# A recurrence after a transformer block on one core: a 19th buffer slot, 16 recomputed steps, three slots loaded earlier, and other engines for five small pieces of work

## What was changed

- SLOTS goes from 18 to 19. The new slot has no room of its own: its w_x half is `ln0_rows`, its x_prime half is the weights (`mats`), so V is copied to `bn_parts` by ScalarE (`V_T`) and `wf`, `wfs_T` move there.
- `REDO` is `range(SLOTS, 51, 2)`: steps 19, 21, ..., 49 (16) instead of 18, 20, ..., 50 (17).
- Slots 10 to 12 are loaded by `load_early`, behind the stores of the last tile, and the arena's tiles are laid out for that. Slots 13 to 17, then slot 18, are loaded after the statistics.
- Step 0 is stored in two halves, each after its own sum.
- The kept copies of the warm state are made by ScalarE in four redone steps instead of by four TensorE matmuls in steps 6 to 9.
- The second half of step 61's sum is done by a TensorE copy to PSUM and a VectorE add instead of by GpSimd.

```diff
-    AHEAD = 10
-    SLOTS = 18
+    AHEAD, EARLY = 10, 3
+    SLOTS = 19
     REDO = list(range(SLOTS, L - TAIL, 2))
...
-        late_wx, late_diag, late_row, late_mm = [xn, xg], [u, gate], [p_u, p_t1], [p_hc, p_hb]
+        late_wx, late_diag, late_row, late_mm = [hid[2], hid[3]], recep, [p_u, p_t1], [p_hc, p_hb]
...
         def wx_step(s):
-            return tail[:, (s - L + TAIL) * NC:(s - L + TAIL + 1) * NC] if s >= L - TAIL else slot(s)[:, 0:NC]
+            if s >= L - TAIL:
+                return tail[:, (s - L + TAIL) * NC:(s - L + TAIL + 1) * NC]
+            return ln0_rows[:, :] if s % SLOTS == SLOTS - 1 else slot(s)[:, 0:NC]
 
         def xp_step(s):
-            return slot(s)[:, NC:2 * NC]
+            return mats[:, :] if s % SLOTS == SLOTS - 1 else slot(s)[:, NC:2 * NC]
...
-        wf, wfs_T = (value_T[:, k * C:(k + 1) * C] for k in range(2))
+        V_T, wf, wfs_T = (bn_parts[:, k * C:(k + 1) * C] for k in range(3))
...
+            def load_early(s):
+
+                for k in range(TPS):
+                    sp.wait_ge(wx_stored[k], 16 * (s + 1))
+                    sp.wait_ge(xp_stored[k], 16 * (s + 1))
+                if s == AHEAD:
+                    sp.wait_ge(xn_ok, NT)
+                    sp.wait_ge(xt_ok, NT)
+                elif s == AHEAD + 1:
+                    sp.wait_ge(u_ok, NT)
+                    sp.wait_ge(t1_tr, NT)
+                else:
+                    sp.wait_ge(u_tr, NT)
+                    sp.wait_ge(t0_ok, NT)
+                    sp.wait_ge(att_mm, NT)
+                load_wx(s)
+                load_xp(s)
...
+            for s in range(AHEAD, AHEAD + EARLY):
+                load_early(s)
             for s in range((NT + 11 - 1 - 10 - 3 + 1) // TPS, L):
                 load_tail(s)
...
             sp.wait_ge(bn_ok, NT)
-            for s in range(AHEAD, SLOTS):
+            sp.wait_ge(wf_ok, 1)
+            sp.wait_ge(wf_turned, 2)
+            for s in range(AHEAD + EARLY, SLOTS - 1):
                 load_wx(s)
                 load_xp(s)
+            load_xp(SLOTS - 1)
+            sp.wait_ge(rse_split, TPS)
+            load_wx(SLOTS - 1)
             for s in list(range(L - 4)) + [L - 2, L - 4, L - 1, L - 3]:
                 if s == L - 1:
-                    sp.wait_ge(added_dve, TPS + 1)
+                    sp.wait_ge(added_dve, TPS + 2)
                     sp.wait_ge(end_act, G + 1)
                 elif s == L - 2:
                     sp.wait_ge(added_dve, TPS)
+                elif s == L - 3:
+                    sp.wait_ge(added_dve, TPS + 1)
+                    sp.wait_ge(added, TPS * s + 1)
                 else:
-                    sp.wait_ge(added, TPS * (s + 1))
-                sp.dma_start(columns(out, s), xp_step(s)).then_inc(out_done[s % 4], 16)
+                    sp.wait_ge(added, TPS * (s + 1) if s else 1)
+                if s == 0:
+                    half = [ap[:, 0:N] for ap in (columns(out, s), xp_step(s))]
+                    sp.dma_start(*half).then_inc(out_done[s % 3], 16)
+                    sp.wait_ge(added, TPS)
+                    half = [ap[:, N:2 * N] for ap in (columns(out, s), xp_step(s))]
+                    sp.dma_start(*half).then_inc(out_done[s % 3], 16)
+                else:
+                    sp.dma_start(columns(out, s), xp_step(s)).then_inc(out_done[s % 3], 16)
...
+            pe.wait_ge(wf_ok, 1)
             pe.wait_ge(bn_ok, NT)
...
-                    if s == KEEP + g:
-                        pe.matmul(warm_kept[g], ident[:, :], warm_y[g], start=True, stop=True)
...
+            pe.matmul(banks[6][:, :], ident[:, :], wx_step(L - 3)[:, N:2 * N], start=True, stop=True).then_inc(end_mm, 1)
             pe.wait_ge(y_ok[0], WARM + L)
             pe.wait_ge(y_ok[1], WARM + L)
-            pe.matmul(banks[6][:, :], ident[:, :], wx_step(L - 1)[:, 0:N], start=True, stop=True).then_inc(end_mm, 1)
+            pe.wait_ge(added_dve, 1)
+            pe.matmul(banks[4][:, :], ident[:, :], wx_step(L - 1)[:, 0:N], start=True, stop=True).then_inc(end_mm, 1)
...
+            last_sum(L - 3, 1, banks[6], 3)
-            last_sum(L - 1, 0, banks[6], 3)
+            last_sum(L - 1, 0, banks[4], 4)
...
+            act.wait_ge(bn_dve, 1)
+            act.activation(V_T, V_in, ACT.Copy).then_inc(wf_ok, 1)
...
                     if s in REDO:
                         act.wait_ge(z_mm[g], WARM + s)
+                        if s == REDO[1 + g]:
+                            act.activation(warm_kept[g], warm_y[g], ACT.Copy)
...
-                for t in range(TPS):
+                for t in range(1 if s == L - 3 else TPS):
```

More of the change, by code:

```diff
@@ L68, in metaformer_kernel @@
         wf_T = sb("wf_T", C)
-        value_T = sb("value_T", HB * C)
-        small_T = sb("small_T", 4 * C)
-        out_T, rec_T, ffn_T, V_T = (small_T[:, k * C:(k + 1) * C] for k in range(4))
+        assert NC == 2 * N == (HB + 4) * C
+        mats = sb("mats", (HB + 4) * C)
+        value_T, small_T = mats[:, 0:HB * C], mats[:, HB * C:]
+        out_T, rec_T, ffn_T, V_in = (small_T[:, k * C:(k + 1) * C] for k in range(4))
         y2_hi, y2_lo = sb("y2_hi", N, f32r), sb("y2_lo", N, f32r)
@@ L76, in metaformer_kernel @@
         ahead = sb("ahead", AHEAD * 2 * NC)
-        arena = sb("arena", (SLOTS - AHEAD) * 2 * NC)
+        arena = sb("arena", (SLOTS - 1 - AHEAD) * 2 * NC)
         arena_at = [0]
@@ L90, in metaformer_kernel @@
         x_tok, x_ch = tile(2), tile(2)
-        (xn,), (xg,), (u,) = (tile() for _ in range(3))
         t0, t1 = tile(2), tile(2)
-        (gate,), (y2,) = (tile() for _ in range(2))
+        (xn,), (xg,), (u,), (gate,), (y2,) = (tile() for _ in range(5))
         rs_bc = wide(2)
@@ L100, in metaformer_kernel @@
         wx = tile(2)
-        assert arena_at[0] * N <= (SLOTS - AHEAD) * 2 * NC
+        assert arena_at[0] * N <= (SLOTS - 1 - AHEAD) * 2 * NC
         key_raw, key_wT, key_g = hid[3], hid[1], hid[2]
@@ L160, in metaformer_kernel @@
         late_first, late_diag_ok, late_row_mm, late_wx_ok = (sem(n) for n in ("late_first", "late_diag_ok", "late_row_mm", "late_wx_ok"))
-        wx_in, xp_in, out_done = sems("wx_in", SLOTS), sems("xp_in", SLOTS), sems("out_done", 4)
+        wx_in, xp_in, out_done = sems("wx_in", SLOTS), sems("xp_in", SLOTS), sems("out_done", 3)
         z_mm, pre_ok, y_ok = sems("z_mm", G), sems("pre_ok", G), sems("y_ok", G)
@@ L168, in metaformer_kernel @@
             sem(n) for n in ("added", "compared", "agreed", "flag_mm", "flag_ok"))
-        seq_in, seq_out, seq_free, seq_z, seq_pre, seq_y, seq_add, seq_zero = (
-            sem(n) for n in ("seq_in", "seq_out", "seq_free", "seq_z", "seq_pre", "seq_y", "seq_add", "seq_zero"))
+        seq_in, seq_out, seq_free, seq_z, seq_pre, seq_y, seq_add = (
+            sem(n) for n in ("seq_in", "seq_out", "seq_free", "seq_z", "seq_pre", "seq_y", "seq_add"))
         LAG = 10
@@ L248, in wx_step @@
         def wx_step(s):
-            return tail[:, (s - L + TAIL) * NC:(s - L + TAIL + 1) * NC] if s >= L - TAIL else slot(s)[:, 0:NC]
+            if s >= L - TAIL:
+                return tail[:, (s - L + TAIL) * NC:(s - L + TAIL + 1) * NC]
+            return ln0_rows[:, :] if s % SLOTS == SLOTS - 1 else slot(s)[:, 0:NC]
         def xp_step(s):
-            return slot(s)[:, NC:2 * NC]
+            return mats[:, :] if s % SLOTS == SLOTS - 1 else slot(s)[:, NC:2 * NC]
         RP = SQ + len(REDO)
-        wf, wfs_T = (value_T[:, k * C:(k + 1) * C] for k in range(2))
+        V_T, wf, wfs_T = (bn_parts[:, k * C:(k + 1) * C] for k in range(3))
+        assert 4 * C <= 6 * BN_EARLY - 3
         rse_rows = [ln0_rows[0:RP, t * N:(t + 1) * N] for t in range(TPS)]
@@ L262, in rse_spread @@
             return bank[:, g * CH % N:g * CH % N + CH]
-        KEEP = 6
         warm_kept = [banks[g][:, CH:2 * CH] for g in range(G)]
@@ L390, in _ @@
                 if e >= 0 and e + SLOTS < L:
-                    sp.wait_ge(out_done[e % 4], 16 * (e // 4 + 1))
+                    sp.wait_ge(out_done[e % 3], 16 * (len(range(e % 3, e + 1, 3)) + (e % 3 == 0)))
                     load_xp(e + SLOTS)
-            for s in out_done:
-                sp.wait_ge(s, 16 * (L // 4))
+            for k in range(3):
+                sp.wait_ge(out_done[k], 16 * (len(range(k, L, 3)) + (k == 0)))
             sp.wait_ge(flag_ok, 1)
@@ L524, in _ @@
             pe.wait_ge(stats_ok["e"], NT)
-            pe.matmul(banks[6][:, 0:1], V_T, neg_half[:, 0:1], start=True, stop=True).then_inc(wf_turned, 1)
+            pe.matmul(banks[6][:, 0:1], V_in, neg_half[:, 0:1], start=True, stop=True).then_inc(wf_turned, 1)
             def v_y(g, y):
                 pe.matmul(banks[g][:, 0:CH], V_T, y, start=True, stop=True).then_inc(z_mm[g], 1)
+            pe.wait_ge(wf_ok, 1)
             pe.wait_ge(bn_ok, NT)
@@ L587, in _ @@
             with pe.If_eq(ok, 0):
-                pe.wait_ge(seq_zero, 1)
+                pe.wait_ge(added_dve, TPS + 3)
```

(7 more changed lines are left out.)

## The computation

```python
# x: (4, 128, 128, 128) float32
x = x + block(ln_c(x))            # token-wise: ln0, ln1, gate, W_out, ln2, whiten, key/value/recep
t = to_tokens(x)                  # (4, 16384, 128)
h = ln_t(t)
Wx = h @ W.T                      # then batch norm over all 65536 rows
Wx = (Wx - mean) * rsqrt(var + 1e-5) * gamma + beta
def step(y, wx):                  # a scan along the sequence
    y = sigmoid(wx + y @ V.T)
    return y, y
out = from_tokens(t + scan(step, 0, Wx))
```

## Baseline

| | before |
|---|---|
| median of 3 runs | 1516.85 us (1515.47 to 1518.12) |
| the profiled execution | 1517.26 us, its span 1515.5 us |
| TensorE, VectorE, ScalarE, GpSimd busy | 98%, 88%, 88%, 75% |
| HBM read, written | 194.98 MB, 101.20 MB |
| phase 2, first warm-up state to the end | 1322.9 to 1515.5 us |

### Its profile

One profiled execution on the slowest core, in us unless ns is written; L12 is line 12 of the kernel. 1 busy time (PEld: TensorE's weight loads), 2 busy tenths in 40 slices (PEclk: granted clock), 3 DMA queues, 4 the chain that ended last, 5 costly groups with the idle time before them and its releaser, 6 DMA issues.

```text
span 1515.5 us, 33261 instructions
## 1 busy us (share of the span) xinstructions
PE 1478.8 (98%) x6561; PEld 1020.0 (67%) x6561; DVE 1339.7 (88%) x5709; ACT 1340.6 (88%) x2750; POOL 1134.0 (75%) x1070
## 2 busy tenths in 40 slices
PE   4999999999999999999999999999999999899998
PEld 3666666666666666666666666666666666477775
DVE  5899999999999999999999999999999997686457
ACT  4999999999999999999999999999999997586557
POOL 7777777777777777777777777777777775359888
PEclk6999999999999999999999999999999999999999
DMA  3354545555555554455544555666666654699999
GB/s 107 129 157 168 163 152 153 157 166 164 148 157 156 166 165 151 156 154 165 164 152 157 155 163 179 203 207 210 214 222 183 188 182 155 187 356 419 419 413 368
DMA packets 126949, 296.73 MB, mean 196 GB/s; under 512 B 21620, under 2 KB 21748, under 8 KB 126904
## 3 DMA queue, kind: packets, MB, share of 16 engines
q1 hardware_dynamic: 126184, 295.39, 59.0%
q10 hardware_dynamic: 720, 0.86, 0.2%
HBM read 194.98 MB, written 101.20 MB: 195 GB/s over the span
## 4 chain that ended last, share of the span: by engine, by line
PE 94%; DVE 2%; DMA 1%; POOL 1%; issue 1%; ACT 1%; ACTq 0%; SPq 0%; DVEq 0%; POOLq 0%
PE bank L439 29%; PE bank L418 11%; PE bank L423 10%; PE bank L425 10%; PE bank L424 10%; PE bank L430 7%; PE bank L494 7%; PE bank L529 6%; PE bank L558 2%; PE bank L559 2%; DVE bank L781 1%; PE bank L541 1%; DMA arena<-in_whiten 0%; ACT arena L903 0%; DMA arena<-rs_rows 0%
## 5 line engine op out<-in xcount | busy, mean ns | idle before, releaser
L439 PE MATMUL bank<-arena,value_T 128*128 128x512 f32 x1024 | 481.5, 592 | 0.4 <-DVE arena L735 0.4
L1062 POOL TENSOR_TENSOR arena<-arena,ln_rows 128x512 f32<-128x512 f32 x128 | 165.0, 1289 | 231.1 <-ACT arena L903 231.1
L600 DVE BATCH_NORM_STATS2 st<-arena 128x6 f32<-128x128 f32 x1536 | 317.1, 273 | 12.5 <-POOL arena L1065 5.9
L423 PE MATMUL bank<-y_hi,key_lo 128*128 128x512 f32 x512 | 323.7, 632 | 0.0
L439 PEld LDWEIGHTS bank<-arena,value_T 128*128 128x128 f32 x1024 | 183.9, 190 | 134.0 <-issue 122.6
L418 PE MATMUL bank<-ident,arena 128*128 128x128 f32 x1536 | 233.2, 275 | 10.3 <-ACT arena L910 7.7
L1023 POOL TENSOR_TENSOR rs_b<-veps_b,neg_half 128x8 f32<-128x8 f32 x130 | 214.2, 1648 | 10.2
L903 ACT ACTIVATE arena<-arena,shift,rs_a 128x128 f32<-128x128 f32 x512 | 209.9, 483 | 12.7 <-DVE shift L664 10.3
L418 PEld LDWEIGHTS bank<-ident,arena 128*128 128x128 f32 x1536 | 187.9, 142 | 47.8 <-ACT arena L910 14.7
L910 ACT ACTIVATE arena<-arena,shift,rs_a 128x128 f32<-128x128 f32 x512 | 210.1, 483 | 1.8 <-DVE shift L680 1.8
L1047 POOL TENSOR_TENSOR rs_a<-veps_a,neg_half 128x8 f32<-128x8 f32 x121 | 198.3, 1638 | 13.8 <-POOL veps_a L1043 6.6
(11 more groups left out here) (180 smaller groups left out, 3055.4 us busy)
## 6 DMA issues: line engine op xcount, KB each, us to landing
arena<-rs_rows SPq DMA_DIRECT2D x130, 512.0 KB, 4.9
arena<-in_x_t SPq DMA_DIRECT2D x128, 256.0 KB, 4.8
arena<-in_x_c SPq DMA_DIRECT2D x128, 256.0 KB, 5.2
x_prime<-arena SPq DMA_DIRECT2D x128, 256.0 KB, 2.0
w_x<-arena SPq DMA_DIRECT2D x128, 256.0 KB, 5.0
ahead<-x_prime SPq DMA_DIRECT2D x40, 512.0 KB, 6.4
out<-ahead SPq DMA_DIRECT2D x40, 512.0 KB, 7.3
arena<-x_prime SPq DMA_DIRECT2D x24, 512.0 KB, 8.1
```

What stands on the lines that cost most here:

```text
L423: pe.matmul(bank, lo, m_hi, start=True, stop=False)
L439: return pe.matmul(p_kv[:, :], value_T[:, j * C:(j + 1) * C], hid[j], start=(j == 0), stop=(j == HB - 1))
L600: s_ = dve.bn_stats(st[k][:, 6 * j:6 * j + 6], tile[:, j * C:(j + 1) * C])
```

## Forecast, written ahead of the run

TensorE was taken as the bound, the DMA close behind. Matmuls 1.85 + redone step 2.5 - VectorE's pace 0.2 + last store 0.4 = 4.5 us, so 1516.85 - 4.5 = 1512.3 us, range 1509.3 to 1515.3.

## Measured

Run time stayed within half a per cent, down by 0.16%.

| | before | changed |
|---|---|---|
| median, 20 runs each | 1516.14 us (1514.93 to 1518.12) | 1514.22 us (1511.99 to 1515.30) |
| ratio of the times | | 0.9984, 95% interval 0.9978 to 0.9991 |
| the profiled execution | 1517.26 us, span 1515.5 us | 1514.18 us, span 1512.4 us |
| first warm state | 1322.93 us | 1322.22 us |
| the flag is written (its cast starts) | 1511.20 us | 1507.05 us |

The change is faster, by 0.16% (interval 0.09% to 0.22%): 1.9 us by the medians, 0.0016 x 1516 = 2.4 us by the ratio. Phase 1 wanders by a microsecond or two from run to run (the first warm state starts between 1320.8 and 1323.1 us in the eight traces of this study), so for every trace the time from the first warm state to the end is taken as well. It fell by 192.57 - 190.18 = 2.39 us, as the ratio has it (the spans are given to 0.1 us).

The account below looks back on a forecast made before the run.

Parts of the forecast that it names:

- one redone step fewer: In the recurrence, 16 redone steps instead of 17 drop one spread (0.65 us) and four extra matmuls (1.85 us), together 2.5 us.
- The recurrence ends 4.1 us earlier: Over the 64 recurrence steps: 1.85 us and 2.5 us taken off TensorE's chain, less 0.2 us, about 4.1 us earlier.
- The kept copies moved to ScalarE: In the recurrence, four identity matmuls keeping the warm state leave TensorE's chain, 1.85 us; ScalarE copies in redone steps.
- The loss in plain steps: In plain steps of the recurrence, VectorE's own pace takes back an estimated 0.2 us of the gain.
- I expect it to stay off the chain: From the loads to the final stores, the DMA, given a start of a few us, was to stay off the chain.
- A transfer less behind that: Behind the DMA's start of a few us, one transfer less was to help the DMA follow the shorter recurrence.
- gains about 0.4 us: At the end, the last store, held by the store before it rather than by GpSimd, gains 0.4 us beside the shift.
- VectorE's sum: At the end, one GpSimd sum goes to VectorE, takes about 0.65 us there and delays the flag by that.
- The way to the other side: DMA queue truly bounds the recurrence, extra sum and waits cancel the gain: about 1517.5 us; slower given 0.05.

## Looking back

### Why the prediction was right in its direction and too large

The forecast was 1512.3 us, 4.5 us less than 1516.85; measured were 1514.22 us against 1516.14, and a ratio that is worth 2.4 us, about half. The range (1509.3 to 1515.3 us) held it, with some luck: the kernel before came out 0.7 us lower over 20 runs than in the three that the forecast was taken from. The favoured outcome, faster by over 0.2%, didn't come: the change is faster by 0.16%, with an interval up to 0.22%. The main cause of the measured gain is the one redone step fewer, which the 19th slot makes possible: with the other compute pieces put back (the kept copies on TensorE, step 61's whole sum on GpSimd), and only the slots, loads and redone steps changed, the kernel still took 1514.38 us, against 1517.46 us of the kernel before beside it. No run separates the step from the slot. And the main cause that the gain isn't larger is the DMA queue: with four stores cut to an eighth the changed kernel took 1512.72 us, 1.5 us less, with the flag and the last store's issue where they were. Of the 2.1 us that are missing from the forecast, 1.1 us were lost in the queue, 0.95 us by the later issue of the last store and 0.1 us in the recurrence.

- **The recurrence ends 4.1 us earlier: right.** Its first comparison came 181.75 us after the first warm state before and 177.71 us after, 4.04 us less. Most of its chain of waits ran through TensorE. One redone step fewer was put at 2.5 us: 2.63 us measured, with the slots and loads in it. The kept copies moved to ScalarE were put at 1.85 us: 1.47 us measured, by putting them back. The loss in plain steps was put at 0.2 us for both together.
- **"I expect it to stay off the chain", of the DMA: wrong, and the main step that failed.** The last two stores landed 2.8 to 3.3 us after their issue before, and 4.2 to 5.0 us after it in the changed kernel; from the last issue to the end it took 5.5 and 6.6 us, so 1.1 us of the gain was lost in the queue (1.5 us against the 5.1 us of the runs whose queue had drained). With the kept copies back on TensorE the recurrence was 1.47 us longer and the kernel took 1514.25 us, the same. The prediction saw the full DMA engines in the steady part and took the few microseconds of slack at the two ends as a reserve. But a recurrence that ends 4 us sooner uses up exactly that: the kernel before had 1.65 us of idle DMA time in the 10 us ahead of its last store, and with four more stores of 5.0 us it grew by 4.4 us, so that only 0.6 us was a reserve.
- **"A transfer less behind that": misleading.** Behind the first store there is one transfer less, but in all there is one more: 195.50 MB were read and not 194.98. What the DMA gained is that it idled less between the loads and the stores, a share of 0.98 and not 0.82 in the 17 us from 1345 us on, (352 - 293) GB/s x 17 us = 1.0 MB or 2.4 us at 417 GB/s. The early loads aren't what fills that stretch: with all nine slots loaded late it moved 403 GB/s. They and the halved store 0 are worth 0.8 us at most, by one trace; the medians don't separate them from nothing. This idle time filled is why the kernel gained more than the 0.6 us of reserve. By estimate, from 1318 to 1362 us it moved (365 - 339) GB/s x 44 us = 1.1 MB more, 2.7 us at 417 GB/s; less one transfer more, 1.3 us, and with the 0.6 us that is 2.0 us, near the 2.4 us measured.
- **The end, "gains about 0.4 us": wrong in sign.** Counted from the first warm state the last store was issued 187.07 us in before and 183.58 us in after, 3.49 us less: 0.6 us less than the recurrence gave. TensorE's copy for VectorE's sum takes two passes of 0.43 us, and they stand ahead of the matmul of step 63's last half: from the first comparison to that matmul it is 3.69 us after and 2.83 us before, 0.86 us more. Step 63's store waits for it, and step 61's goes behind that one. VectorE's sum itself delays the flag by 0.66 us, as forecast (0.65), and the flag isn't what ends the kernel. With both compute pieces back, GpSimd's last sum came 2.6 us later than in the changed kernel and the end not at all.
- **The sum as it came out:** 2.63 + 1.47 for the recurrence (4.04 us by its end), less 0.6 at the last issue, less 1.1 in the queue, is 2.4 us; 192.57 - 190.18 = 2.39 us was measured from the first warm state to the end.

The way to the other side that the prediction named, a DMA queue that is the bound of the recurrence (1517.5 us), had the right resource in the wrong place. The recurrence didn't wait for the queue: four more stores left the flag where it was in both kernels (184.77 and 188.15 us). The queue bounds the end behind it, and it doesn't eat the gain whole, since the kernel before ended on GpSimd's sum, with its last stores landing 2.8 to 3.3 us after their issue, and not on the queue.

The Trainium skill bears on the reading of TensorE's busy share: "Perfetto Trace Analysis", "Identifying the Most-Contended Engine", warns that the matmul busy share doesn't tell how near to the limit TensorE is, and under "What 'DMA-bound' means" it has the 16 DMA engines as one of the things that a kernel can be bound on. The trace has both sides: TensorE busy for 50 of 50 us and the DMA share at 1.03 in the same rows. Only runs that moved one of the two told which one sets the end.

### What to carry to other kernels

Where an engine's chain and the DMA queue are both full, shortening the chain pays only until the slack of the queue is gone. That slack is at most the idle time of the DMA engines up to the last store (1.65 us here, of which added stores found 0.6 us), and isn't read from the chain. The landing time of the last stores tells it: about 3 us for 512 KB with a drained queue in these runs, 4.2 to 5.0 us when transfers were what was waited for. Then the next microseconds are bought with fewer bytes or with work for the DMA in its idle stretches, and pieces of compute moved off the chain (here 1.5 us of matmuls and one GpSimd sum) buy nothing until that is done.

### What the runs showed of the hardware

A queue that is full to the end doesn't stop at once. In the changed kernel the DMA rate faded over about 1.5 us (first fence), in the one with four stores cut it broke off (second). The windows are of half a microsecond; the last two columns are the DMA share and GB/s:

```profile
1508.00:1508.50 0.50, 0.00 (x0) 0.00 (x0) 0.00 (x0) 0.00 (x0) 0.00 (x0) 1.00 1.01 401
1508.50:1509.00 0.50, 0.00 (x0) 0.00 (x0) 0.00 (x0) 0.00 (x0) 0.00 (x0) 0.77 0.67 262
1509.00:1509.50 0.50, 0.00 (x0) 0.00 (x0) 0.00 (x0) 0.00 (x0) 0.00 (x0) 0.50 0.22 90
1509.50:1510.00 0.50, 0.00 (x0) 0.00 (x0) 0.00 (x0) 0.00 (x0) 0.00 (x0) 0.50 0.10 41
```

```profile
1508.50:1509.00 0.50, 0.00 (x0) 0.00 (x0) 0.00 (x0) 0.00 (x0) 0.00 (x0) 0.50 0.73 279
1509.00:1509.50 0.50, 0.00 (x0) 0.00 (x0) 0.00 (x0) 0.00 (x0) 0.00 (x0) 0.50 0.00 0
```

A share of 0.22 and then 0.10 of 16 engines is that of three or four and then one or two of them at work, on average over the window, and the kernel waits for the last. The 0.2 MB moved in the last three windows (262, 90 and 41 GB/s) would take 0.5 us at 417 GB/s and took 1.5 us. So a saturated queue costs more at its end than bytes by rate. The Trainium skill, "DMA: Bandwidth & Descriptors", "Why a DMA increments its semaphore by 16 and not by 1", has the engines of one transfer finish independently of each other, with the semaphore complete at the last of them; with that the trace agrees. Which engines are late, and why, these traces don't tell.

Loads and stores together ran at 417 GB/s over 110 us (1370 to 1480 us, in both kernels). The same page, "Where 436 GB/s comes from", puts the ceiling of the ports at 435 GB/s and a limit of about 358 GB/s on transfers between HBM and SBUF; the trace agrees with the first and went past the second, on one core that ran alone.
